# Graph attention, eight cores: the last pair's probabilities turned on VectorE and moved by DMA instead of transposed on TensorE, with new orders and PSUM banks

**Trace summary.** How to read it: one execution, slowest core, us unless ns; L and a number is a source line. 1 busy time by engine, 2 the same in 40 slices (tenths; PEclk the granted TensorE clock), 3 DMA queues, 4 the chain that set the end, 5 groups by cost and what they waited for, 6 DMA issues and landing times.

```text
span 156.0 us, 4688 instructions; the slowest of 8 cores (153.9 to 156.0 us)
## 1 busy us (share of the span) xinstructions
PE 146.0 (94%) x1393; PEld 126.7 (81%) x1393; DVE 122.9 (79%) x571; ACT 126.8 (81%) x488; POOL 108.7 (70%) x129
## 2 busy tenths in 40 slices
PE   7897989999999999999999999999999999999950
PEld 5587978777998877888988887889999988998840
DVE  0462587568999999989999999469999959974870
ACT  3474599999599969999988969999999596986421
POOL 4000249979998999878879999574978957962421
PEclk9999999999999999999999999999999999999999
DMA  5893998213342357667567464676486586677122
GB/s 102 210 232 68 350 291 227 80 30 81 78 120 65 78 134 228 153 153 194 124 154 203 136 151 105 179 221 158 110 248 154 141 248 186 154 178 254 38 76 101
DMA packets 13660, 24.16 MB, mean 155 GB/s; under 512 B 2882, under 2 KB 8770, under 8 KB 13636
## 3 DMA queue, kind: packets, MB, share of 16 engines
q1 hardware_dynamic: 13636, 23.87, 57.2%
HBM read 9.71 MB, written 3.15 MB: 82 GB/s over the span
## 4 chain that ended last, share of the span: by engine, by line
PE 29%; SPq 23%; DMA 12%; ACT 12%; DVE 12%; issue 8%; DVEq 0%; POOL 0%; POOLq 0%; ACTq 0%
SPq L231 20%; ACT probs L454 9%; DVE neg_a L572 5%; DMA xT_raw<-xT_dram 4%; PE score_bank L320 3%; DMA staging<-wqk_dram 3%; DMA staging<-wv_dram 3%; PE turn_bank L281 3%; PE turn_bank L285 3%; PE turn_bank L289 3%; PE turn_bank L354 2%; DMA out_dram<-y_sb 2%; PE turn_bank L304 2%; PE turn_bank L305 2%; PE turn_bank L308 2%
## 5 line engine op out<-in xcount | busy, mean ns | idle before, releaser
L454 ACT ACTIVATE probs<-neg_a,fold 128x128 f32<-128x128 f32 x192 | 74.5, 396 | 3.9 <-DVE staging L626 2.4
L760 POOL TENSOR_TENSOR probs<-probs,row_scale 128x768 f32<-128x768 f32 x31 | 45.3, 1474 | 4.9 <-DVE row_scale L594 4.3
L739 POOL TENSOR_TENSOR fold<-neg_a 128x384 f32<-128x384 f32 x32 | 33.0, 1043 | 22.6 <-DVE fold L572 22.6
L572 DVE CUSTOM_DVE_ANT_0 neg_a<-score_bank,adj_sb 128x128 f32<-128x128 f32 x192 | 42.9, 284 | 4.9 <-PE score_bank L320 4.6
L454 ACT ACTIVATION_READ_ACCUMULATOR probs<-neg_a,fold 128x1 f32 x192 | 37.5, 195 | 0.0
L626 DVE STREAM_TRANSPOSE staging<-probs 128x768 f32<-128x768 f32 x28 | 27.2, 970 | 4.2 <-POOL probs L760 4.1
L281 PE MATMUL turn_bank<-xT_hi,w_hi 128*128 128x512 f32 (+1 forms) x90 | 22.6, 359 | 1.8 <-ACT qkT L437 1.1
L289 PE MATMUL turn_bank<-xT_lo,w_hi 128*128 128x512 f32 (+1 forms) x90 | 21.8, 351 | 0.0
L285 PE MATMUL turn_bank<-xT_hi,w_lo 128*128 128x512 f32 (+1 forms) x90 | 21.8, 351 | 0.0
L281 PEld LDWEIGHTS turn_bank<-xT_hi,w_hi 128*128 128x128 f32 x90 | 14.9, 188 | 5.3 <-ACT qkT L437 1.5
L437 ACT ACTIVATE qkT<-turn_bank 128x512 f32<-128x512 f32 (+1 forms) x30 | 14.6, 503 | 4.5 <-PE turn_bank L289 4.4
(11 more groups left out here) (53 smaller groups left out, 244.9 us busy)
## 6 DMA issues: line engine op xcount, KB each, us to landing
pT<-staging SPq DMA_DIRECT2D x96, 96.0 KB, 2.2
xT_raw<-xT_dram SPq DMA_DIRECT2D x8, 384.0 KB, 4.5
x_sb<-x_dram SPq DMA_DIRECT2D x16, 192.0 KB, 3.3
out_dram<-y_sb SPq DMA_DIRECT2D x16, 192.0 KB, 3.1
pT<-staging SPq DMA_DIRECT2D x32, 48.0 KB, 1.9
staging<-wqk_dram SPq DMA_DIRECT2D x6, 192.0 KB, 3.9
adj_sb<-adj_dram SPq DMA_DIRECT2D x4, 256.0 KB, 4.5
staging<-wv_dram SPq DMA_DIRECT2D x1, 576.0 KB, 5.1
```

Source lines behind the costliest of these rows:

```text
L454: last = nc.scalar.activation(probs[t % PROB_BUFS][:, u, :], neg_a[t % NEG_BUFS][:, u, :], ACT.Exp, bias=fold[t % NEG_BUFS][:, u, N // 2:N ...
L572: last = nc.vector.tensor_tensor_reduce(out=neg_a[t % NEG_BUFS][:, u, :], in0=score_bank[:, r, c * N:(c + 1) * N], in1=adj_sb[q % 2][:, b, ...
L739: nc.gpsimd.tensor_tensor(fold[t % NEG_BUFS][:, u, 0:N // 2], neg_a[t % NEG_BUFS][:, u, 0:N // 2], neg_a[t % NEG_BUFS][:, u, N // 2:N], AL ...
L760: nc.gpsimd.tensor_tensor(probs[t % PROB_BUFS][:, u, :], probs[t % PROB_BUFS][:, u, :], row_scale[t % 2][:, u].unsqueeze(2).broadcast_to([ ...
```

**Starting point.**

| what | value |
|---|---|
| time of three runs | 159.08, 159.60, 159.65 us, median 159.6 us |
| span of the profiled execution, slowest core | 156.0 us (cores 153.9 to 156.0) |
| busy TensorE / ScalarE / VectorE / GpSimd | 146.0 / 126.8 / 122.9 / 108.7 us |
| exponential L454: activate, then read of the sum | 396 ns and 195 ns, x192 |
| DMA pT<-staging (L231), whole pair | x96, 96.0 KB each, 2.2 us to landing |
| last stretch (120 to 156 us), mean of one: y L478, v L444, oT_hi L473, pT L465 on ScalarE | 708, 482, 481, 486 ns |
| same stretch: VectorE turn L626, GpSimd scaling L760 | 968 ns, 1473 ns |
| granted TensorE clock, slowest core | 0.999 |

**Task.**

```python
# x: (128 graphs, 128 nodes, 384), 12 heads of 32
q = (x @ Wq.T).reshape(B, N, 12, 32)
k = (x @ Wk.T).reshape(B, N, 12, 32)
v = (x @ Wv.T + bv).reshape(B, N, 12, 32)
a = einsum('bnhd,bmhd->bhnm', q, k) * SCALE + adj[:, None]
a = softmax(where(all(a == 0, axis=-1), -inf, a)); a = nan_to_num(a)
o = einsum('bhnm,bmhd->bnhd', a, v).reshape(B, N, 384)
y = layernorm(x + o @ Wo.T + bo)
```

**Modification.** The last pair takes the same way as the others: `turn_blocks(14..15)` on VectorE, `move(7)` by 16 DMAs, and `attend(14)` and `attend(15)` wait for `moved`. `transpose_probs`, `keep_pT`, the identity, and the half-graph calls of the last graphs (`invert_sum`, `row_factor`, `live_row`, `scale_last_probs`) go. The call orders of all five engines and the bank tables are new; what each remaining call does is not. On TensorE `scores(15)` now stands ahead of `project_v(12)` and `project_out(7)`.

```diff
-LAST_TURNED = 14
...
-PT_BANK = ((1, 3, 0, 1), (1, 0, 3, 2))
...
-            for k in range(8, 16):
-                store(k)
+            load_xT(2, 0); load_xT(2, 1); move_graph(0); move_graph(1); load_xT(3, 0); load_adj(2); load_x(4)
+            move(1); load_xT(3, 1); move(2); store(0); load_adj(3); move(3); load_x(5); move(4); load_x(8)
+            store(2); load_x(7); store(1); load_x(6); move(5); store(3); load_x(10); store(4); load_x(9)
+            move(6); store(5); load_x(11); store(6); store(8); load_x(12); store(7); move(7); load_x(13)
+            store(9); load_x(14); store(10); load_x(15); store(11); store(13); store(14); store(12); store(15)
...
-            def transpose_probs(t, r):
...
                 if t == 0:
                     pe.wait_ge(first_moved, MOVES)
-                elif t < LAST_TURNED:
+                else:
                     pe.wait_ge(moved[pair % 2], MOVES * (pair // 2 + 1))
-                else:
-                    pe.wait_ge(pT_done, ROWS * (t - LAST_TURNED + 1))
...
-            scores(14); attend(8); attend(9); project_v(12); project_out(8); project_out(9); scores(15)
-            attend(10); attend(11); project_v(13); project_v(14); project_out(10); project_out(11)
-            for k in range(0, 4):
-                transpose_probs(14, k)
-            project_v(15)
-            for k in range(0, 4):
-                transpose_probs(15, k)
-            attend(12); attend(13); project_out(12); project_out(13); attend(14); attend(15)
-            project_out(14); project_out(15)
+            scores(12); project_out(4); project_v(8); scores(13); attend(6); attend(7); project_out(5)
+            project_v(9); scores(14); project_out(6); project_v(10); attend(8); attend(9); project_v(11)
+            scores(15); project_v(12); project_out(7); project_out(8); project_v(13); attend(10); attend(11)
+            project_v(14); project_out(9); attend(12); attend(13)
+            for k in range(10, 13):
+                project_out(k)
+            project_v(15); project_out(13); attend(14); attend(15); project_out(14); project_out(15)
...
-            def keep_pT(t, r):
...
+            keep_v(9); keep_v(10); normalise(4); exp_row(14, 0); exp_row(14, 1); keep_v(11); keep_oT_hi(8)
+            exp_row(14, 2); exp_row(14, 3)
             for r in range(0, 4):
                 exp_row(15, r)
+            normalise(5); keep_v(12); keep_oT_hi(9); normalise(6); keep_v(13); normalise(7); keep_oT_hi(10)
+            normalise(8); keep_oT_hi(11); keep_v(14); keep_oT_hi(12); normalise(9); normalise(10)
+            keep_oT_hi(13); normalise(11); keep_v(15); normalise(12); keep_oT_hi(14); keep_oT_hi(15)
...
-            def invert_sum(t, h):
-            def row_factor(t, h):
-            def scale_last_probs():
...
+            invert_sums(14); keep_oT_lo(7); row_factors(14); bias_row(15, 2); bias_row(15, 3); keep_oT_lo(8)
+            sum_row(15, 0); residual(7); statistics(7); sum_row(15, 1); mean_and_var(7); invert_sums(15)
+            residual(8); row_factors(15); statistics(8); keep_oT_lo(9); mean_and_var(8); turn_blocks(14, 0)
+            turn_blocks(14, 1); turn_blocks(15, 0); turn_blocks(15, 1); keep_oT_lo(10); residual(9)
```

More of the change, by code:

```diff
@@ L48 @@
 T_COLS = BLOCKS * 2 * HEADS * BLOCK
[L50 to L54, removed]
-PT_BANK = ((1, 3, 0, 1), (1, 0, 3, 2))
+QK_BANK = ((0, 1, 2, 3, 0, 1),
+           (2, 3, 0, 1, 2, 3),
+           (0, 1, 2, 3, 0, 1),
+           (2, 3, 2, 3, 2, 0),
+           (3, 2, 3, 1, 2, 3))
+V_BANK = (2, 3, 0, 1, 2, 0, 2, 0, 0, 0, 1, 2, 2, 3, 3, 2)
+O_BANK = (2, 0, 3, 1, 2, 0, 2, 3, 0, 1, 2, 0, 2, 1, 3, 1)
+Y_BANK = (3, 3, 3, 1, 1, 1, 2, 3, 0, 1, 3, 0, 3, 0, 2, 3)
 def attention_kernel(nc, x, xT, adj, wqk, wv, wo, biases, out):
@@ L381, in _ @@
                                  start=True, stop=True)
-            for k in range(0, 6):
-                project_qk(0, k)
+            for r in range(0, 6):
+                project_qk(0, r)
             project_qk(1, 0); scores(0)
-            for k in range(1, 5):
-                project_qk(1, k)
-            scores(1); project_qk(1, 5)
-            for k in range(0, 4):
-                project_qk(2, k)
-            scores(2); project_qk(2, 4); project_qk(2, 5); scores(3); project_v(0); project_v(1)
@@ L409, in _ @@
-            for k in range(0, 4):
-                transpose_probs(15, k)
-            attend(12); attend(13); project_out(12); project_out(13); attend(14); attend(15)
-            project_out(14); project_out(15)
+            for r in range(1, 4):
+                project_qk(1, r)
+            scores(1); project_qk(1, 4); project_qk(1, 5); project_qk(2, 0); scores(2); project_qk(2, 1)
+            project_qk(2, 2); scores(3)
+            for r in range(3, 6):
+                project_qk(2, r)
@@ new lines, in _ @@
+            project_v(0); project_v(1); scores(4); project_v(2); project_v(3); attend(0); scores(5)
+            project_out(0); project_qk(3, 0); scores(6); project_qk(3, 1); project_qk(3, 2); attend(1)
+            scores(7)
+            for r in range(3, 6):
+                project_qk(3, r)
+            project_out(1); scores(8); project_v(4); project_v(5); attend(2); attend(3); scores(9); project_v(6)
+            project_v(7); project_out(2); attend(4); attend(5); scores(10); project_out(3); project_qk(4, 0)
@@ new lines, in _ @@
+            project_qk(4, 1); scores(11)
+            for r in range(2, 6):
+                project_qk(4, r)
+            scores(12); project_out(4); project_v(8); scores(13); attend(6); attend(7); project_out(5)
[4 more added lines that the diff above has]
+                project_out(k)
@@ L482, in _ @@
             keep_w_hi(0); keep_xT_hi(0, 0)
-            for k in range(1, 4):
+            for k in range(1, 5):
                 keep_w_hi(k)
[L485 to L492, removed]
@@ L493, in _ @@
-            keep_qk(2, 1); keep_w_hi(7)
-            for r in range(1, 4):
-                exp_row(1, r)
-            keep_qk(2, 2); keep_qk(2, 3); exp_row(2, 0); exp_row(2, 1); keep_qk(2, 4); exp_row(2, 2)
-            exp_row(2, 3); keep_qk(2, 5); keep_v(0); keep_v(1)
+            keep_qk(0, 0); keep_w_hi(5)
+            for r in range(1, 4):
+                keep_qk(0, r)
+            keep_xT_hi(0, 1); keep_qk(0, 4); keep_qk(0, 5); keep_qk(1, 0); keep_bias_hi(); keep_qk(1, 1)
+            keep_w_hi(6); keep_xT_hi(1, 0); keep_qk(1, 2); keep_qk(1, 3); keep_xT_hi(1, 1); exp_row(0, 0)
@@ new lines, in _ @@
+            keep_qk(1, 4); keep_qk(1, 5)
+            for r in range(1, 4):
+                exp_row(0, r)
+            exp_row(1, 0); keep_qk(2, 0); keep_qk(2, 1); exp_row(1, 1); exp_row(1, 2); keep_w_hi(7)
+            keep_qk(2, 2); exp_row(1, 3); keep_qk(2, 3)
+            for r in range(0, 3):
+                exp_row(2, r)
+            keep_qk(2, 4); keep_qk(2, 5); exp_row(2, 3); keep_v(0)
+            for r in range(0, 3):
+                exp_row(3, r)
+            keep_v(1); exp_row(3, 3); keep_xT_hi(2, 0); keep_oT_hi(0); keep_xT_hi(2, 1)
@@ L498, in _ @@
+            for r in range(0, 3):
+                exp_row(4, r)
+            keep_qk(3, 0); keep_v(2); exp_row(4, 3)
+            for r in range(0, 3):
+                exp_row(5, r)
+            keep_qk(3, 1); exp_row(5, 3); exp_row(6, 0); keep_qk(3, 2); keep_oT_hi(1); exp_row(6, 1)
+            keep_qk(3, 3); exp_row(6, 2); exp_row(6, 3); keep_qk(3, 4); keep_qk(3, 5)
             for r in range(0, 4):
-                exp_row(3, r)
-            keep_xT_hi(2, 0); keep_xT_hi(2, 1); keep_oT_hi(0); keep_v(2); exp_row(4, 0); keep_v(3)
@@ L501, in _ @@
[L501 removed]
+                exp_row(7, r)
+            keep_v(3); keep_v(4); normalise(0); keep_v(5); keep_oT_hi(2); exp_row(8, 0); exp_row(8, 1)
+            normalise(1); keep_v(6); exp_row(8, 2); keep_xT_hi(3, 0); keep_oT_hi(3); keep_v(7); keep_xT_hi(3, 1)
+            exp_row(8, 3); exp_row(9, 0); keep_oT_hi(4)
             for r in range(1, 4):
[L503 to L505 removed]
@@ L506, in _ @@
-            keep_qk(3, 5); exp_row(6, 3); keep_oT_hi(1); normalise(0); exp_row(7, 0); keep_v(5)
+                exp_row(9, r)
+            keep_qk(4, 0); exp_row(10, 0); exp_row(10, 1); keep_oT_hi(5); exp_row(10, 2); keep_qk(4, 1)
+            exp_row(10, 3); keep_qk(4, 2); exp_row(11, 0); keep_qk(4, 3); exp_row(11, 1); exp_row(11, 2)
+            keep_qk(4, 4); keep_qk(4, 5); exp_row(11, 3); normalise(2)
+            for r in range(0, 3):
+                exp_row(12, r)
+            keep_v(8); keep_oT_hi(6); exp_row(12, 3); exp_row(13, 0); normalise(3); keep_oT_hi(7)
@@ L514, in _ @@
[L514 to L520, removed]
-            exp_row(13, 0); normalise(5); keep_v(9); exp_row(13, 1); keep_v(10); exp_row(13, 2)
@@ L522, in _ @@
-            keep_v(11); normalise(6); exp_row(13, 3); keep_oT_hi(8); normalise(7); keep_oT_hi(9)
-            keep_v(12)
-            for r in range(0, 4):
-                exp_row(14, r)
```

(94 more changed lines are left out.)

110 lines of the change are left out of this document (15 added, 95 removed).

**Predicted.** TensorE was taken to bound the kernel: 2.9 us of transposes go, about 1.6 us of that is lost to the longer way to attend(14), 1.3 us kept, so 159.6 - 1.3 = 158.3 us, range 155.9 to 162.2 us.

**Outcome.** Change in run time: +4.5%.

The changed kernel takes 166.12 us (165.43 to 166.57) where the kernel before takes 159.34 us beside it: ratio 1.0447, 95% interval 1.0407 to 1.0486. It is 4.5% slower. The profiled execution's slowest core spans 164.6 us (156.0 before); the cores lie between 158.1 and 164.6 us, where they lay between 153.9 and 156.0.

A forecast was written before the change was run, and what follows sets the result against it.

The forecast's parts named there:

- That TensorE's stream bounds, and that 24 transposes leaving it save 2.9 us: TensorE, from 20 us on: busy almost without a gap; without all 24 transposes the span could fall from 156.0 to 153.1 us.
- The 13.0 us from last turn to attend: Kernel before: turns of graph 13 end at 126.7 us, attend(12) behind their move starts at 139.6 us; taken for attend(14).
- The time at which the turns would be done: Graph 15 on VectorE: turns done by about 129.2 us, exponentials by about 125 us, to end at 153.1 us.
- ScalarE's idle stretches: ScalarE: 9.5 us idle in the first 20 us, then 3.3, 2.8 and 3.4 us; about 5 us had to come out.
- the 4.2 us of the sum: Graph 15: from exponentials by about 125 us to turns by about 129.2 us, with two scalings and a turn between.
- From attend(14) to the end 10.9 us: Kernel's end: from attend(14), at 145.1 us in the kernel before, to the end it takes 10.9 us.
- The way to the other side: Kernel's end: exponentials only 5 us earlier, attend(14) waits some 5 us for move(7), 161.9 us; slower by over 0.5%: 0.33.

**Why the prediction was wrong.**

The prediction was 158.3 us, 1.3 us faster, with a range of 155.9 to 162.2 us; measured were 166.12 us beside 159.34 us.

**The main cause.** Both halves of the change cost time by themselves. The new orders (with the bank tables that came with them) make TensorE wait for other engines in mid-kernel: between 20 and 146 us it is idle 5.3 us where it was idle 1.2 us, and loses 1.5 us to the lower clock where it lost none (means of the eight cores). That is 5.6 us against the 2.9 us of transposes that went. It shows alone: with the new orders kept and the last pair put back on TensorE the kernel still took 164.35 us, 1.041 times the kernel before (1.032 to 1.049), with TensorE idle 5.4 us. And the DMA way of the last pair is too long for the time at which its probabilities are ready: with the old orders kept it cost 6.3%, and with the new ones TensorE still waits 1.5 us for the last move. At the end the late stores add 2.2 us: the mean span ends 8.1 us after TensorE's last matmul, against 5.7 us before, and 5.9 us with two stores taken off SyncE's queue. That the mid-kernel waits are the price of running the softmax of the last pair ahead is my reading; it rests on the wait at 126 us described below, and the wait at 82 us has another source, attend(4) called ahead of project_out(3) and scores(10).

**That TensorE's stream bounds, and that 24 transposes leaving it save 2.9 us: the measurement was right, the use of it was wrong.** With the old orders kept and only the way of the last pair changed, the transposes were gone and the kernel took 168.43 us, 1.063 times the kernel before: TensorE waited instead.

**The 13.0 us from last turn to attend: right.** In the changed kernel it is 13.3 us on the mean of the cores (134.5 to 147.8 us); the 16 issues, one behind the other on SyncE's queue, are 10.7 us of that (9.9 to 11.5 us on single cores): 0.62 us each, and on most cores one that took up to 2.3 us. The Trainium skill, page "DMA: Bandwidth & Descriptors", section "Queues, rings and completion order", says that SyncE and ScalarE each own one row of rings on the same 16 DMA engines. No run here settles whether a second queue shortens a move: with ScalarE issuing half of the last move the kernel took 163.83 us, but ScalarE's own late copies stalled TensorE 2.26 us.

**The time at which the turns would be done: this step failed.** The prediction needed the turns of graph 15 by about 129.2 us and the exponentials by about 125 us, and took it that half the missing time could come out of ScalarE's idle stretches. The exponentials came close: 126.8 us on the mean, 7.5 us earlier than before. But from there to the last turn it took 7.7 us, not the 4.2 us of the sum, because GpSimd's last two scalings and VectorE's row factors stand behind the means and residuals of graphs 7 and 8, which wait for TensorE's project_out(7) and (8). The turns ended at 134.5 us, 5.3 us late; on the slowest core at 137.3 us, 8.1 us late, with exponentials that ended at 129.6 us. VectorE's timeline on that core shows residual(8) (L571) waiting for project_out(8), and the row factors of graph 15 (L544) behind it:

```profile
131.79 0.56 DVE L571 TENSOR_TENSOR y_sb<-turn_bank,x_sb 128x384 f32<-128x384 f32 x1 [0.49 <-PE turn_bank L348]
132.27 0.17 DVE L544 TENSOR_REDUCE row_scale<-factors 128x12 f32<-128x24 f32 x1
```

The chain that ended last shows GpSimd: the second scaling of graph 14, then the two of graph 15 (L672), with the layer norm's small calls (L681, L684) between. The first scaling of graph 15 starts 3.0 us behind the last exponential:

```profile
129.24 1.43 POOL probs L672
...
131.27 0.53 POOL inv_std L681
...
131.89 0.26 POOL shift L684
...
132.52 1.47 POOL probs L672
134.00 0.51 POOL inv_std L681
...
134.87 1.44 POOL probs L672
```

**That running the softmax ahead is free for TensorE: assumed without a word, and wrong.** This weighs as much as the late turns. Less the transposes, TensorE would have come to attend(14) at 140.9 us (143.8 - 2.9, means); it came at 146.3 us, 5.4 us late, and the move 1.5 us behind it. So either step alone would have made the kernel slower instead of faster. The prediction counted only the wait for the last move; it did not ask what TensorE would do while ScalarE and VectorE were still at the softmax of graphs 14 and 15. On the slowest core it waits 1.96 us for a move just ahead of 82 us and 2.24 us just ahead of 126 us, each time followed by slow matmuls. The second wait is for a bank that VectorE empties with a call placed behind `invert_sums(14)`, which waits for all exponentials of graph 14.

**From attend(14) to the end 10.9 us: too short.** It is 13.8 us on the slowest core and 13.3 us on the mean (11.1 us before). The stores of graphs 9 and 10 stand behind the last move in SyncE's order, and the residual of graph 14, which needs the same buffer as graph 10, waited 3.11 us for a store. With the two stores issued by ScalarE the kernel took 162.83 us, 1.025 times the kernel before, about 3 us less. This cost was in the printed order of SyncE's calls and could have been read there.

**The sum on the mean of the cores**: attend(14) starts 4.0 us later (147.8 against 143.8). Up to it there are 2.9 us less for transposes, 5.1 us more idle time behind the first 20 us (the wait for the last move among it), 1.5 us of lower clock, and 1.4 us less of both in the first 20 us, which makes 2.3 us; 1.7 us is not placed. Then TensorE's last piece is 0.2 us shorter, and from TensorE's end to the end of the span it takes 2.4 us more: the span is 6.2 us longer.

**The way to the other side** was named (161.9 us): exponentials at about 130 us, and attend(14) waiting some 5 us for the move. On the slowest core the exponentials did end at 129.6 us, but attend(14) waited 1.41 us and not 5, because TensorE's own stream was late too; the mid-kernel waits, the half-speed matmuls, the later turns and the stores were not in it.

**What stays open.** Which resource sets the pace of the softmax in the new orders was not settled, nor which of the five call orders or the bank tables carries the cost. Five calls moved so that the two waits were gone left the kernel at 165.43 us (1.044), with TensorE idle 5.8 us in other places, the last turn still ending at 134.8 us, and the lower clock back on five cores behind a longer wait for the last move. With the same five calls moved and the last pair on TensorE it took 163.32 us (1.028, 1.021 to 1.036). So the two waits are rather where a lack of ready work showed than its cause; what sets that lack no run shows.

**What to carry to other kernels.**

Work taken off the busiest engine is worth its time only if the replacement's latency fits; ask by when its input must be ready, follow that time back through every in-order list (here the row factors, the scalings and what stands ahead of them), and then ask what the bounding engine will do while the others hurry. A burst of DMA issues on one queue also delays every load and store listed behind it: read what the reuse of each buffer waits for. And when a stall is removed and the sum of idle time stays, as here (5.3 and 5.8 us), the stall was probably a symptom: look at the sum over the stretch, not at the one wait.

**What the runs showed of the hardware.**

The same wait did not cost the same on every core. In one profiled execution of the changed kernel all eight cores wait 2.23 to 2.28 us ahead of project_out(7). On six of them the granted clock then fell: the matmuls behind it start every 0.32 us instead of every 0.17 us, 1.6 to 1.7 us lost. On cores 3 and 5 it stayed at 1.00. Core 3, which had the shortest span (158.1 us), by stretch:

```profile
120.00:125.00 5.00, 3.16 (x18) 3.05 (x19) 4.93 (x25) 4.74 (x25) 4.80 (x7) 1.00 0.76 215
125.00:130.00 5.00, 5.00 (x69) 4.55 (x68) 4.93 (x14) 3.85 (x8) 4.79 (x8) 1.00 0.66 161
```

The slowest core, 7, lost this twice (3.4 us), core 3 not at all. The longer wait doesn't decide it: at 82 us core 2 waited 2.31 us and kept its clock, and core 7 waited 1.96 us and lost it. Waits of 1.51 us and 1.33 us, in the kernel with five calls moved, lowered no core's clock before 146 us. The Trainium skill, page "TensorE: Matmul & The Clock Gate", section "What's actually happening", tells of two states of this clock, 2.4 GHz and 1.2 GHz; the distance of the matmuls, 0.32 against 0.17 us, nearly doubled, agrees. So the waits of about 2 us in this kernel's matmul stream had a price that changed from core to core, 0 or about 1.7 us, and the measured time is that of the slowest of eight. The spread of the cores' spans grew from 2.1 to 6.5 us; the clock is at most 3.4 us of that.
